# Unread TensorE products during the first loads and ahead of two turnings of each of the last three graphs, in a four-layer graph network

### What is the reference?

```python
def reference(x, adj, ...):                 # x (32, 256, 128) f32, adj (32, 256, 256) int
    h = relu(layernorm(x)); x = x + L0(h, adj)   # 8 heads, softmax over edges either way,
                                                 # Wo, layernorm, feed-forward 128-512-128, layernorm
    h = relu(layernorm(x)); x = x + L1(h, adj)   # graph attention: leaky_relu(l_i + r_j), masked softmax, @ hW
    h = relu(layernorm(x)); x = x + L2(h, adj)   # relations: four scores (h * a_k) @ h.T, picked by adj, softmax, @ h
    h = relu(layernorm(x)); x = x + L3(h, adj)   # graph attention as in L1, then elu
    return x
```

### What does the change do?

TensorE gets a helper that makes `n` products of the bf16 identity with the identity repeated to 512 columns into one PSUM bank; nothing reads them, and the next turning writes the bank anew. It is called with 16 products after the identities are there and ahead of the wait for the first loads, and with 5 products in `turn_rows`, for the names `ln1` and `rel` of graphs 29, 30 and 31, after the wait for the bank and ahead of the wait for the tile. Nothing else differs; 16 + 6 x 5 = 46 products are added.

```diff
+            def keep_busy(dst, n):
+
+                for _ in range(n):
+                    pe.matmul(dst.rearrange("p (a n) -> p a n", n=P), identb[:],
+                              identb[:].rearrange("p (o n) -> p o n", o=1).broadcast_to([P, 512 // P, P]),
+                              start=True, stop=True, skip_group_check=True)
+
             pe.wait_ge(ident_ready, 2)
+            keep_busy(s_ps[:, 0].rearrange("p a n -> p (a n)"), 16)
             pe.wait_ge(first_loaded, 16 * FIRST_LOADS)
...
                     pe.wait_ge(emptied["o_turned"], g.done())
                     src = ctx_n[:, g.place(2)]
                 else:
+                    if name in ("ln1", "rel") and g.k > B - 4:
+                        keep_busy(bank(use)[:], 5)
                     pe.wait_ge(y_done[name], g.done(2))
                     src = y_rows(name, g)
```

### What did one profiled run look like?

The page is one execution under the profiler, slowest core; times in us unless marked ns, Lnnn a source line. Parts: engine busy times, 40 slices in busy tenths (PEclk is TensorE's granted clock), DMA queues, the critical chain, the costliest instruction groups (busy, mean ns, idle before and its releaser), DMA issues.

```text
span 864.5 us, 23875 instructions
## 1 busy us (share of the span) xinstructions
PE 799.8 (93%) x6424; PEld 653.1 (76%) x6424; DVE 706.6 (82%) x3125; ACT 727.1 (84%) x1857; POOL 498.7 (58%) x1129
## 2 busy tenths in 40 slices
PE   3689999999999999999999999999999999998653
PEld 2456788888888888888888888888888888776442
DVE  3676888889989999888989899988889998856532
ACT  1157799999999999999999999999999999998642
POOL 3345666666666676666666666766666664445311
PEclk9999999999999999999999999999999999999785
DMA  4532332332333222232333322222323213000000
GB/s 104 147 100 77 75 65 71 63 81 82 80 82 74 63 76 68 65 78 65 81 81 81 82 64 77 73 69 64 78 67 93 69 57 75 2 8 8 7 7 12
DMA packets 91923, 57.66 MB, mean 67 GB/s; under 512 B 10896, under 2 KB 87696, under 8 KB 91792
## 3 DMA queue, kind: packets, MB, share of 16 engines
q1 hardware_dynamic: 90016, 55.29, 25.4%
q10 hardware_dynamic: 1776, 0.85, 0.4%
HBM read 39.07 MB, written 16.78 MB: 65 GB/s over the span
## 4 chain that ended last, share of the span: by engine, by line
PE 84%; DVE 5%; issue 5%; ACT 4%; POOL 1%; DMA 1%; SPq 0%; POOLq 0%; DVEq 0%; ACTq 0%
PE small L2112 13%; PE small L2387 10%; PE small L2306 7%; PE o_ps L2261 6%; PE small L2294 6%; PE small L2362 6%; PE s_ps L2216 6%; PE st_ps L2246 6%; PE st_ps L2244 6%; PE small L2193 4%; PE small L2320 3%; PE small L2363 3%; PE small L2203 2%; PE small L2283 2%; PE small L2179 1%
## 5 line engine op out<-in xcount | busy, mean ns | idle before, releaser
L1501 DVE CUSTOM_DVE_ANT_0 masked<-s_ps,pen 128x256 bf16<-128x256 f32 x512 | 191.3, 417 | 9.0 <-PE s_ps L2216 8.9
L863 ACT ACTIVATE pT<-st_ps 128x512 f32<-128x512 f32 x256 | 151.7, 613 | 18.7 <-PE st_ps L2246 18.5
L1617 DVE COPY_PREDICATED u_rel<-rel_is,small 128x512 f32<-128x512 uint16 x128 | 94.0, 735 | 21.1 <-PE small L2363 17.6
L2216 PE MATMUL s_ps<-ks,qs 96*128 96x256 bf16 x512 | 98.6, 278 | 1.1 <-DVE mx L1501 1.0
L2246 PE MATMUL st_ps<-qs,ks 98*128 98x256 bf16 x512 | 98.7, 273 | 0.0
L2244 PE MATMUL st_ps<-pen,identb 128*128 128x512 bf16 x256 | 97.8, 382 | 0.0
L2362 PE MATMUL small<-hT_rel,hTa 128*128 128x256 f32 x256 | 80.4, 396 | 1.0 <-ACT vals_gat L916 0.5
L2246 PEld LDWEIGHTS st_ps<-qs,ks 98*128 98x128 bf16 x512 | 50.6, 99 | 33.7 <-issue 0.8
L2387 PE MATMUL small<-vals_gat,prT_gat 128*128 128x129 f32 x512 | 72.7, 285 | 1.6 <-ACT prT_gat L975 1.6
L603 POOL TENSOR_TENSOR x<-u_elu,x 128x256 f32<-128x256 f32 x32 | 23.3, 728 | 82.4 <-DVE u_elu L1667 82.4
L2387 PEld LDWEIGHTS small<-vals_gat,prT_gat 128*128 128x128 f32 x512 | 63.2, 194 | 9.4 <-ACT prT_gat L975 8.6
(11 more groups left out here) (167 smaller groups left out, 2357.6 us busy)
## 6 DMA issues: line engine op xcount, KB each, us to landing
scratch_dram<-parts SPq DMA_DIRECT2D x32, 384.0 KB, 2.3
qs<-scratch_dram SPq DMA_DIRECT2D x192, 64.0 KB, 2.9
ks<-scratch_dram SPq DMA_DIRECT2D x192, 64.0 KB, 3.0
adj_i<-in_adj_dram SPq DMA_DIRECT2D x32, 256.0 KB, 3.4
x<-in_x_dram SPq DMA_DIRECT2D x32, 128.0 KB, 3.2
out_dram<-x SPq DMA_DIRECT2D x32, 128.0 KB, 1.9
hid<-in_L_gnn_W_dram ACTq DMA_DIRECT2D x2, 256.0 KB, 6.4
qs<-mT SPq DMA_DIRECT2D x32, 8.0 KB
```

What stands on the lines that cost most here:

```text
L863: act.activation(pT[:, n % R_PT], st_ps[:, s % 2], ACT.Exp, scale=QK_SCALE).then_inc(exp_done, 1)
L1501: ins = dve.tensor_tensor_reduce(masked[:, t, i], s_ps[:, t, i], pen0[:, g.place(R_PEN0), t], -1.0, -LOWEST, ALU.add, ALU.min, mx[:, g.pla ...
L2216: ins = pe.matmul(s_ps[:, t, i], qs[0:MROW, vs, h0 + i, t * P:(t + 1) * P], ks[0:MROW, vs, h0 + i, :], start=True, stop=True, skip_group_c ...
```

### How long did it take before?

| | |
|---|---|
| median of 3 runs | 865.57 us (865.51 to 866.31) |
| profiled execution, its own time | 866.3 us |
| span of the profiled execution | 864.5 us |
| granted TensorE clock, mean | 0.977 |
| PE busy (products and turnings) | 799.8 us, 93% |
| DVE busy | 706.6 us, 82% |
| ACT busy | 727.1 us, 84% |
| POOL busy | 498.7 us, 58% |
| share of PE in the chain that ended last | 84% |

### What was expected?

TensorE was taken to bound the kernel almost to the end (PE busy 93%). Terms -0.2 + 3.3 + 0.5 + 2.15 - 1.5 - 0.8 gave about +3.4 us: 869.0 us, range 865.6 to 872.0.

### Faster or slower?

About level: a run takes 0.43% more time than it did.

The changed kernel took 870.21 us, median of six runs (869.5 to 871.29), beside 866.93 us for the kernel before in its six runs (865.51 to 867.79). The ratio is 1.0043, with a 95% interval of 1.0032 to 1.0053: 3.7 us slower, between 2.8 and 4.6. Every loss given in us beside a ratio is the ratio less 1, times the time of the kernel before; it need not equal the difference of the two medians. The profiled execution took 870.28 us, its span is 868.2 us against 864.5 us.

What follows compares the result with a forecast made beforehand.

Steps and rivals of the forecast that it cites:

- The price of a product: Each added 512-column product, like the kernel's mask product, takes 0.22 us at full clock, 0.43 us at half.
- The ln1 groups: Near the end, the three ln1 turnings follow other TensorE work without a pause: 3 x 1.1 = +3.3 us.
- The start: Before the first loads, 16 products fit TensorE's idle time until 10.64 us; the four turnings after may gain: -0.2 us.
- The rel group of graph 29: Ahead of graph 29's rel turning, which has some slack: five products cost +0.5 us.
- The rel group of graph 30: Ahead of graph 30's rel turning, 1.91 us of idle time swallows the five; clock perhaps up somewhat longer: -0.8 us.
- The rel group of graph 31: Ahead of graph 31's rel turning, no idle time, half clock: +2.15 us; earlier clock rise may give back 1.5 us.
- The strongest way to the other side: Clock stays high through both late pauses: some 3 us won from 807.90, 2.6 us after 829; 863.2 us; faster 0.12.

Runs made afterwards that it cites:

- the first experiments: Four kernels, each against the kernel before: only ln1 groups (ratio 1.0037), these at ten products (1.0077), only rel groups (0.9998), only the 16 start products (0.9997).

### Why the prediction held, and which of its steps did not

The main cause of the outcome: TensorE was busy without a pause where three of the six groups were put, ahead of the turnings of the ln1 tile of graphs 29, 30 and 31. Each group held it for 5 x 0.216 = 1.08 us, and the later work came 1.06, 1.10 and 0.89 us later, as read from the start of the next feed-forward in the trace with these groups alone. With these three groups alone the kernel was 3.2 us slower (ratio 1.0037, 1.0024 to 1.0050); the whole change was 3.7 us slower (ratio 1.0043, 1.0032 to 1.0053). With ten products in each group it was 6.7 us slower (1.0077). With the same products behind the turning it was 4.2 us slower (1.0049, 1.0035 to 1.0063; 3.1 us by the steps in its trace), though the tile was then turned on time: it is the time in the queue that costs, not the delay of the tile.

- **The price of a product, 0.22 us at full clock and 0.43 us at half.** The prediction read it from a product of the kernel with the same 512 columns, and it held: ten of them took 2.16 us at full clock, five took 2.14 us at half. The Trainium skill, page "TensorE: Matmul & The Clock Gate", section "Wait — 56ns, not 53.3ns?", gives 215.7 ns and 426.7 ns for products of 512 columns back to back at the two clocks; the traces agree (216 ns and 428 ns).
- **The ln1 groups, +3.3 us.** The step was that all three cost their full length, as TensorE has no pause there. The mechanism was right and the size nearly so: 3.05 us with these groups alone. In the whole change the steps are 1.06, 1.10 and, together with the rel group of graph 29, 1.15 us. The rows to read were those of the turnings themselves: no idle time ahead of them, and the engine busy on both sides. In the kernel before, for graphs 29 and 30:

```profile
746.50 0.38 PE L2112 MATMUL small<-ident,y_ln 128*128 128x128 f32 x2
...
769.30 0.38 PE L2112 MATMUL small<-ident,y_ln 128*128 128x128 f32 x2
```

- **The start, -0.2 us.** The step was that the 16 products fit into idle time and win next to nothing. Nothing speaks against it, but so small an effect could not be measured: with the 16 products alone the ratio was 0.9997 (0.9987 to 1.0007). They are free, because TensorE had nothing to do until 10.6 us. They win next to nothing: 3.0 to 3.5 us of idle time lie behind them, and the four turnings that follow ran at half speed in one execution and at full speed, worth some 0.5 us, in another; the products after those ran at half speed in both.
- **The rel group of graph 29, +0.5 us.** It cost 0.25 us, by the trace with the rel groups alone. Some 0.8 us of it went into short waits that were there before, one of them the 0.36 us that the turning of `ctx_n` behind it had waited for VectorE.
- **The rel group of graph 30, -0.8 us for a clock that stays up longer.** This step failed. The group did fill part of the pause (0.74 us of idle time instead of 1.91), and the y_rel turning took 0.44 us instead of 0.52; but in five other executions without this group it took 0.41 us twice, 0.62 once and 0.66 us twice, so even that little is not shown to be the group's doing. Then 2.91 us of idle time follow, and the turning of y_gat behind them took 0.66 us in all eight profiled executions, with the group and without it: the clock had fallen by then. Nothing was won where the critical products stand.
- **The rel group of graph 31, +2.15 us less 1.5 us.** The step was that the group costs 2.15 us at half clock and that an earlier rise of the clock gives 1.5 us back. The mechanism was right, the term for what comes back was too small. The clock rose under the unread products and not under those of the relations layer; these started at full clock, and in the end the last relation score came 7.73 us after the turning of y_gat in both kernels. This depends on when the clock rises without the group: in two other executions without it the same stretch took 7.35 and 7.21 us. Alone the group gave a ratio of 1.0002 (0.9993 to 1.0011). The last attention turning came 0.1 to 0.2 us later.

So the forecast of +3.4 us came out at +3.7 us of measured loss, with two steps that missed in opposite directions: a gain of 0.8 us that did not come, and a cost of 0.65 us that was nearly nothing. That these two nearly cancel is luck; what carried the forecast is the cost of the ln1 groups. The time itself, 869.0 us forecast and 870.21 measured, is off mostly because the kernel before took 866.93 us in its six runs and 865.57 in the three that the forecast started from.

The strongest way to the other side had been, in the prediction, that the clock stays at 2.4 GHz through both late pauses, worth some 3 us and 2.6 us. (Its sum of costs, 3.8 us, left out the group of graph 31, which at full clock takes 1.08 us more.) After the change the clock stood at half again where both stretches begin. From 2 us windows of the changed kernel (stretch, length, busy of PE, PEld, DVE, ACT, POOL, granted clock, DMA):

```profile
812.00:814.00 2.00, 1.44 (x7) 1.21 (x6) 0.00 (x0) 1.15 (x3) 0.08 (x1) 0.50 0.00 0
814.00:816.00 2.00, 1.86 (x8) 1.31 (x7) 0.00 (x0) 1.43 (x4) 0.00 (x0) 0.50 0.00 0
...
830.00:832.00 2.00, 0.00 (x0) 0.00 (x0) 0.38 (x2) 1.09 (x4) 1.20 (x4) 1.00 0.00 0
832.00:834.00 2.00, 1.52 (x5) 0.88 (x6) 0.00 (x0) 0.72 (x2) 0.00 (x0) 0.52 0.00 0
```

Of the two groups that could serve the clock, that of graph 30 stood with a second pause between it and the work to be sped up, and that of graph 31 stood behind the pause, not in it.

### What carries over to other kernels?

Before work is added to hold TensorE's clock up, look at the row of the place: with idle time in front of it the work is free; without, it cost nearly its full length here (0.9 to 1.1 us for 1.08), ahead of the turning as well as behind it. By these traces it can help only if no pause is left between it and the products that are to run fast; no kernel here filled a pause to its end, so that such a filling pays was not shown. Read the gain from the time of those products, not from the share of busy time.

### What did the runs show of the hardware?

**The record of the clock can be missing at the start.** In the kernel before, the profile gives a granted clock of 1.00 from the beginning. But a product of 512 columns took 0.43 us at 47.87 us, the time of 1.2 GHz, and 0.22 us from 50.8 us on. In the profile of the change, with the same work at the same speed, the record shows 0.50 from 16 to 50 us. Durations of a known product are the safer reading. A high recorded mean is then no sign of a quick execution: of 15 runs of the kernel before, timed on one chip, the nine with a mean of 0.979 took 866.5 to 867.34 us, and the six with 0.967 to 0.975 took 865.38 to 866.17. The same page of the Trainium skill, section "Seeing it yourself", warns that the trace's clock events have been seen to be unreliable; this trace agrees.

**The same work meets another clock in another execution.** With the 16 products at the start alone, nothing was changed after 10 us, yet in its profiled execution the clock fell near 785 us, in the pauses around the attention output, where the kernel before had kept 1.00. Windows (columns as above) of that kernel, and of the kernel before:

```profile
784.00:792.00 8.00, 6.30 (x24) 4.95 (x24) 4.43 (x20) 5.82 (x17) 3.49 (x10) 0.57 0.06 16
```

```profile
784.00:792.00 8.00, 6.28 (x40) 5.13 (x40) 5.95 (x22) 7.60 (x21) 4.22 (x11) 1.00 0.06 16
```

Busy for as long, TensorE did 24 instructions instead of 40 in 8 us, and the next feed-forward came 2.4 us later. In the kernel with ten products in each ln1 group a shorter such fall came near 789 us, in the other six profiles none.

The first 50 us differ too. A kernel that differs from the kernel before only from 745 us on, by its ln1 groups, began the second product of the feed-forward of graph 0 at 67.12 us, the kernel before at 68.80. Of these 1.68 us, 0.17 were there when the first turning began, at 10.47 and 10.64 us; most of the rest comes where the same products meet another clock. One of them, in the kernel before and then in the other:

```profile
36.26 1.06 PE L2203 MATMUL small<-wqkvT,hT_front 128*128 128x128 f32 x4
```

```profile
34.88 0.61 PE L2212 MATMUL small<-wqkvT,hT_front 128*128 128x128 f32 x4
```

Over the eight profiles that feed-forward began between 67.06 and 69.07 us. The 23 runs of the kernel before that stood beside the first experiments spread from 865.34 to 867.88 us; the two differences, 2.4 and up to 2.0 us, are nearly as large, but what spreads these runs was not shown. A single trace can thus be off by 2 us for a reason that is not in the edit. The same page of the Trainium skill, section "What's actually happening", says that how many products run at the lower clock when a kernel starts varies from run to run; here the 67.12 and 68.80 us of the same work agree.
